# Cross-attention and MoE on eight cores: softmax from scores computed again with keys on partitions

## The edit

The maxima are still taken by VectorE from scores with queries on partitions, now of all eight units, in eight banks. The scores are then computed a second time with keys on partitions, mask matmul included (scoresT), into the bank whose maxima are done. The negated maxima of a sequence are gathered in one tile, as a rounded high part and its remainder, transposed once by TensorE, copied by ScalarE (keep_maxT), and added to the second scores by matmuls against rows of ones (shift). ScalarE then takes one exp of 512 columns per unit, straight into the layout that the product with the values wants, so the probability transposes and their copies are gone. Ten dummy matmuls stand between the waits for the maxima, six before scoresT and four before the two transposes of the maxima; those of the later part are placed anew. VectorE takes part of ScalarE's copies, sequence 0 goes through projection and second normalization ahead of sequence 1's division, and GpSimd takes the inverse deviations and gate powers after five of the nine weights instead of after all.

```diff
@@ -44,8 +44,7 @@
     AHEAD = 2
     UP_PAIRS, ACT_SLOTS = 4, 8
     BIAS_AFTER = 6
-    DVE_SHIFTS = (6,)
-    DVE_KEEPS = (1, 3, 5, 6)
+    SPLIT_FIRST = 5
     ctx = ExitStack()
     with ctx:
@@ -90,9 +89,10 @@
         q_low, k_low = sb("q_low", [P, TOK], f32r), sb("k_low", [P, TOK], f32r)
         q_parts, k_parts = sb("q_parts", [P, GROUPS, TOK], f32r), sb("k_parts", [P, GROUPS, TOK], f32r)
         values = sb("values", [P, NB, HEADS, VC], f32)
-        neg_max = sb("neg_max", [P, UNITS, GROUPS], f32)
-        shifted = sb("shifted", [P, GROUPS, P], f32)
-        prob, probT = sb("prob", [P, 3, GROUPS, P], f32), sb("probT", [P, 2, GROUPS * P], f32)
+        max_rows, max_ones = sb("max_rows", [P, GROUPS], f32), sb("max_ones", [P, GROUPS, P], f32r)
+        maxes, max_high = sb("maxes", [P, NB, P], f32), sb("max_high", [P, NB, STRIPS, GROUPS], f32r)
+        maxT = sb("maxT", [P, NB, P], f32r)
+        probT = sb("probT", [P, UNITS, GROUPS * P], f32)
         o_raw = sb("o_raw", [P, UNITS, P], f32)
         inv_sum, o_norm = sb("inv_sum", [P, UNITS, GROUPS], f32), sb("o_norm", [P, NB, HEADS, DH], f32)
         oT = sb("oT", [P, NB, P], f32)
@@ -124,21 +124,24 @@
             return psum[:, 512 * first:512 * (first + count)].rearrange("p (g t) -> p g t", g=count)[:, :, 0:size]
...
+        PV_FIRST = [512 * 1 + P * u for u in range(4)] + [512 * 2 + P * j for j in range(3)] + [512 * 7]
+        o_psum = [psum[:, first:first + P] for first in PV_FIRST]
+        O_PIECES = ((0, (0, 1, 2, 3)), (1, (4, 5, 6)), (1, (7,)))
+        maxT_psum = [bank(3, 0, P), bank(7, 0, P)]
+        oT_psum, wo_psum = [bank(b, 0, P) for b in (1, 3)], [bank(b, P, D) for b in (1, 3)]
+        xn2T_psum = [bank(b, 0, P) for b in (1, 3)]
         gate_psum = [bank(n, 0, E) for n in (6, 7)]
+        def score_bank(u):
+            return u
+        def exp_bank(u):
+            return 0 if u == UNITS - 1 else u
+        def max_column(b, j, part):
+            return maxes[:, b, :].rearrange("p (j r) -> p j r", j=STRIPS)[:, j, part:2 * GROUPS:2]
         def up_psum(n):
             return bank(n // 2 % UP_PAIRS, TOK * (n % 2), TOK)
@@ -231,16 +237,26 @@
                 pool.wait_ge(s_wh, i + 1)
                 g.tensor_tensor(w_low[:, i, :], w_raw[:, i, 0:F], w_high[:, i, :].bitcast(f32), ALU.subtract).then_inc(s_wl, 1)
+            def ones_for_maxima():
+                pool.wait_ge(s_strip, 1)
+                pairs = ident_strip[:, 0:2 * GROUPS].rearrange("p (g h) -> p g h", h=2)
+                g.tensor_tensor(max_rows[:, :], pairs[:, :, 0], pairs[:, :, 1], ALU.add).then_inc(s_mr, 1)
+                pool.wait_ge(s_mr, 1)
+                g.tensor_copy(max_ones[:, :, :], max_rows[:, :].rearrange("p (g a) -> p g a", a=1).broadcast_to([P, GROUPS, P])).then_inc(s_mo, 1)
             inverse_std(slice(0, NB), 1)
+            ones_for_maxima()
             high_w(0)
             for i in range(E1):
                 if i + 1 < E1:
                     high_w(i + 1)
                 low_w(i)
...
+                if i == SPLIT_FIRST - 1:
+                    inverse_std(slice(NB, NB + 1), 2)
+                    inverse_std(slice(NB + 1, NB + 2), 3)
+                    exp_gate(0)
+                    exp_gate(1)
             def weigh_bias():
                 rows = bd_rows[:, :, :].rearrange("p (a e) d -> p a e d", a=1).broadcast_to([P, NB, E1, D])
@@ -289,25 +305,12 @@
             def exps(u):
...
+                act_e.wait_ge(s_sT, u + 1)
+                a.activation(probT[:, u, :], bank(exp_bank(u)), ACT.Exp).then_inc(s_ex, 1)
+            def keep_maxT(b):
+                act_e.wait_ge(s_mT, b + 1)
+                a.activation(maxT[:, b, :], maxT_psum[b], ACT.Copy).then_inc(s_mc, 1)
             def keep_o(piece):
                 b, units = O_PIECES[piece]
@@ -325,26 +328,21 @@
                 act_e.wait_ge(s_xT2, b + 1)
                 a.activation(f[:, seq(b)], xn2T_psum[b], ACT.Copy).then_inc(s_f, 1)
-            exps(0)
             act_e.wait_ge(s_row, 16)
             a.activation(tanh_gates[:, :], gates, ACT.Tanh).then_inc(s_tanh, 1)
-            for u in range(UNITS):
-                if u + 1 < UNITS:
-                    exps(u + 1)
-                if u not in DVE_KEEPS and u != LAST:
-                    keep_probT(u)
-                if u == 4:
-                    keep_o(0)
-            keep_o(1)
-            keep_last_probT()
-            keep_oT(0)
+            keep_maxT(0)
+            exps(0)
+            exps(1)
+            exps(2)
+            keep_maxT(1)
+            for u in range(3, UNITS):
+                exps(u)
             keep_o(2)
-            keep_o(3)
+            keep_f(0)
             keep_oT(1)
             a.activation(gelu_probe[:, :], tanh_gates[:, 0:1], ACT.Gelu)
             act_e.wait_ge(s_small, 16)
-            keep_f(0)
             keep_f(1)
             def gelu(n):
@@ -421,36 +419,37 @@
             def maxima(u):
                 dve.wait_ge(s_s, u + 1)
...
+                dve.wait_ge(s_mz, 1)
+                v.tensor_reduce(max_column(u // STRIPS, u % STRIPS, 0), bank(score_bank(u)).rearrange("p (g k) -> p g k", g=GROUPS), AX.X, ALU.max,
                                 negate=True).then_inc(s_mx, 1)
...
+            def split_maxima(b):
+                rows = maxes[:, b, :].rearrange("p (j r) -> p j r", j=STRIPS)
+                dve.wait_ge(s_mx, STRIPS * (b + 1))
+                v.tensor_copy(max_high[:, b, :, :], rows[:, :, 0:2 * GROUPS:2]).then_inc(s_mh, 1)
+                dve.wait_ge(s_mh, b + 1)
+                v.tensor_tensor(rows[:, :, 1:2 * GROUPS:2], rows[:, :, 0:2 * GROUPS:2], max_high[:, b, :, :].bitcast(f32), ALU.subtract).then_inc(s_ml, 1)
+            def keep_o(piece):
+                b, units = O_PIECES[piece]
+                first, last = units[0], units[-1]
+                dve.wait_ge(s_pv, last + 1)
+                in_psum = psum[:, PV_FIRST[first]:PV_FIRST[first] + P * len(units)]
+                v.tensor_copy(o_raw[:, first:last + 1, :].rearrange("p u q -> p (u q)"), in_psum).then_inc(s_or_dve, 1)
+            def keep_oT(b):
+                dve.wait_ge(s_oT, b + 1)
+                v.tensor_copy(oT[:, b, :], oT_psum[b]).then_inc(s_oc, 1)
             def divide(n):
...
+                b, units = O_PIECES[n]
                 first, count = units[0], len(units)
                 j = slice(first % STRIPS, first % STRIPS + count)
                 out = o_norm[:, b, :, :].rearrange("p (g j) d -> p j g d", j=STRIPS)[:, j, :, :]
...
+                o = psum[:, PV_FIRST[first]:PV_FIRST[first] + P * count].rearrange("p (u g c) -> p u g c", u=count, g=GROUPS)
+                dve.wait_ge(s_ot, n + 1)
                 v.reciprocal(inv_sum[:, first:first + count, :], o[:, :, :, DH]).then_inc(s_sum, 1)
                 dve.wait_ge(s_sum, n + 1)
                 v.tensor_tensor(out, o[:, :, :, 0:DH], inv_sum[:, first:first + count, :].rearrange("p u (g a) -> p u g a", a=1)
@@ -491,31 +490,26 @@
             low_q(1)
             keep_q_half(0)
             keep_q_half(1)
-            maxima(0)
-            maxima(1)
-            maxima(2)
-            for u in range(UNITS):
-                if u in DVE_KEEPS:
-                    keep_probT(u)
-                if u + 3 < UNITS:
-                    maxima(u + 3)
-                if u + 3 in DVE_SHIFTS:
-                    shift(u + 3)
-                if u == 5:
-                    divide(0)
-            keep_last_probT()
-            divide(1)
-            divide(2)
-            residual(0)
-            norm2_stats(0)
+            for b in range(NB):
+                for j in range(STRIPS):
+                    maxima(STRIPS * b + j)
+                split_maxima(b)
+            keep_o(0)
+            divide(0)
+            keep_oT(0)
             dve.wait_ge(s_tanh, 1)
             for b in range(NB):
                 v.tensor_scalar(weight[:, b, 0:1], tanh_gates[:, 1:2], SHARED_WEIGHT, None, ALU.mult).then_inc(s_shared, 1)
+            residual(0)
+            norm2_stats(0)
+            keep_o(1)
+            normalize2(0)
+            divide(1)
+            divide(2)
             residual(1)
             norm2_stats(1)
-            normalize2(0)
+            split_f(0)
             normalize2(1)
-            split_f(0)
             split_f(1)
             gate_logits(0)
             gate_logits(1)
@@ -678,66 +672,75 @@
             spread_q(0)
             keep_clock(3, into=2)
...
+            def score_parts(b, j, g):
+                own = strip(j)
+                return q_parts[own, g, seq(b)], k_parts[own, g, seq(b)]
+            def scores(b):
                 pe.wait_ge(s_qp_act, b + 1)
                 pe.wait_ge(s_qp_dve, b + 1)
                 if b == 0:
                     pe.wait_ge(s_vc, 1)
                     pe.wait_ge(s_ql, NB)
...
+                units = range(STRIPS * b, STRIPS * (b + 1))
                 for u in units:
...
```

(143 more changed lines are left out.)

16 lines of the change are left out of this document (removed).

## The program it belongs to

```python
x = x + tanh(g_xattn[0]) * xattn(layernorm(x), ctx, ctx, mask, Wq, Wk, Wv, Wo)   # x, ctx: 16 x 128 x 128 f32
x = x + tanh(g_ffn[0]) * ffn(layernorm(x), ...)

def xattn(query, key, value, mask, ...):     # 16 heads of 8 columns
    scores = einsum('bhqd,bhkd->bhqk', q, k) / sqrt(8)
    scores = where(mask, scores, -1e9)
    attn = softmax(scores, axis=-1)
    return (attn @ v, heads joined) @ Wo.T

def ffn(x, ...):                             # 8 experts and a shared one, 128 -> 512 -> 128
    top 2 of sigmoid(x @ gate_w.T + gate_bias), divided by their sum
    gelu(x @ Wu.T + bu) @ Wd.T + bd, weighed and summed; + 0.1 * shared expert
```

## Baseline

| part | value |
|---|---|
| median of 3 runs | 72.68 us (71.76 to 73.67) |
| profiled execution | 71.66 us, span of its slowest core (core 4) 69.7 us |
| spans of the eight cores | 67.7, 66.9, 68.3, 68.2, 69.7, 67.7, 67.5, 67.4 us |
| mean granted TensorE clock of the eight cores | 0.950, 0.974, 0.950, 0.950, 0.927, 0.950, 0.975, 0.975 |
| busy on core 4 | TensorE 60.7, VectorE 30.3, ScalarE 32.1, GpSimd 33.3 us |
| scores begin / first up matmul, core 4 | 12.2 / 37.9 us |
| transposes of a unit (L714), full / half clock | 0.59 / 1.05 us |
| product with the values of a unit (L735), full / half clock | 0.36 / 0.59 us |
| two dummy matmuls (L623), full clock | 0.43 us |
| end of GpSimd's split of the ninth weight | 29.9 us |

### Profiler output for the unedited kernel

One profiled execution on the slowest core, in us unless ns is written; L12 is line 12 of the kernel. 1 busy time (PEld: TensorE's weight loads), 2 busy tenths in 40 slices (PEclk: granted clock), 3 DMA queues, 4 the chain that ended last, 5 costly groups with the idle time before them and its releaser, 6 DMA issues.

```text
span 69.7 us, 1311 instructions; the slowest of 8 cores (66.9 to 69.7 us)
## 1 busy us (share of the span) xinstructions
PE 60.7 (87%) x473; PEld 45.8 (66%) x473; DVE 30.3 (43%) x97; ACT 32.1 (46%) x88; POOL 33.3 (48%) x38
## 2 busy tenths in 40 slices
PE   3999979906999999598954999999999999999960
PEld 1336545405547517464403999999999999999950
DVE  2957672393306404984875101992303030314340
ACT  0702143269942970583741682718172644627100
POOL 4914000397999999910330097029999920000000
PEclk9999999996555558999999999999999999999999
DMA  0739279999998710000000000000000000000011
GB/s 0 203 95 81 61 230 291 353 303 353 364 333 337 323 74 0 0 5 5 9 0 0 0 0 0 0 0 0 9 0 0 0 0 0 0 0 0 0 31 44
DMA packets 2757, 6.11 MB, mean 88 GB/s; under 512 B 560, under 2 KB 1456, under 8 KB 2752
## 3 DMA queue, kind: packets, MB, share of 16 engines
q1 hardware_dynamic: 2432, 5.86, 25.0%
q0 software_dynamic: 32, 0.04, 3.8%
q10 hardware_dynamic: 288, 0.15, 0.8%
HBM read 5.91 MB, written 0.13 MB: 87 GB/s over the span
## 4 chain that ended last, share of the span: by engine, by line
PE 70%; DMA 11%; DVE 7%; ACT 5%; SPq 1%; issue 1%; POOL 1%; ACTq 0%
PE psum L815 23%; DMA wvo<-wvo_in 11%; PE psum L714 7%; PE psum L803 7%; PE psum L805 6%; PE psum L804 6%; PE psum L735 5%; PE psum L691 4%; PE psum L696 4%; ACT prob L300 3%; PE psum L623 2%; DVE neg_max L424 2%; PE psum L675 1%; DVE shifted L433 1%; ACT prob L296 1%
## 5 line engine op out<-in xcount | busy, mean ns | idle before, releaser
L353 ACT ACTIVATE act<-psum,small 128x256 f32<-128x256 f32 x36 | 14.1, 475 | 13.4 <-PE psum L805 13.4
L815 PE MATMUL psum<-w_raw,act 128*128 128x128 f32 x144 | 17.4, 275 | 0.0
L815 PEld LDWEIGHTS psum<-w_raw,act 128*128 128x128 f32 x144 | 16.7, 192 | 0.0
L803 PE MATMUL psum<-f_high,w_high 128*128 128x256 f32 x36 | 10.9, 302 | 1.0 <-DVE f_low L475 1.0
L592 DVE SCALAR_TENSOR_TENSOR moe<-psum,weight,moe 128x128 f32<-128x128 f32 x16 | 5.0, 346 | 15.5 <-PE psum L815 15.5
L232 POOL TENSOR_TENSOR w_low<-w_raw,w_high 128x512 fp32r<-128x512 f32 x9 | 11.3, 1261 | 0.0
L623 PE MATMUL psum<-idle 128*128 128x512 bf16 x29 | 10.1, 475 | 1.1 <-DVE idle L375 1.1
L804 PE MATMUL psum<-f_high,w_low 128*128 128x256 f32 x36 | 10.0, 279 | 0.0
L805 PE MATMUL psum<-f_low,w_high 128*128 128x256 f32 x36 | 10.0, 279 | 0.0
L300 ACT ACTIVATE prob<-psum,neg_max 128x128 f32<-128x128 f32 x28 | 7.8, 402 | 3.9 <-DVE neg_max L424 3.9
L714 PE MATMUL psum<-identf,prob 128*128 128x128 f32 x28 | 6.4, 370 | 3.2 <-ACT prob L300 2.4
(11 more groups left out here) (102 smaller groups left out, 66.1 us busy)
## 6 DMA issues: line engine op xcount, KB each, us to landing
w_raw<-wffn_in SPq DMA_DIRECT2D x9, 512.0 KB, 11.9
bd_rows<-bd_in SPq DMA_DIRECT2D x1, 576.0 KB, 15.0
ctxT<-ctxT_in ACTq DMA_DIRECT2D x1, 128.0 KB, 3.5
x<-x_in SPq DMA_DIRECT2D x1, 128.0 KB, 3.8
wkq<-wkq_in SPq DMA_DIRECT2D x1, 128.0 KB, 3.8
wvo<-wvo_in SPq DMA_DIRECT2D x1, 128.0 KB, 7.7
out<-moe SPq DMA_DIRECT2D x2, 64.0 KB, 1.5
row<-row_in POOLq DMA_DIRECT2D x1, 37.0 KB, 8.0
```

Source lines behind the costliest of these rows:

```text
L353: a.activation(act[:, n % ACT_SLOTS, :], up_psum(n), ACT.Gelu, bias=bu[:, n:n + 1]).then_inc(s_ge, 1)
L803: mm(up_psum(n), w_high[:, i, chunk], f_high[:, :], start=True, stop=False)
L815: last = mm(y_psum(i, b), act[:, (FC * i + c) % ACT_SLOTS, seq(b)], w_raw[:, i, F + P * c:F + P * (c + 1)], start=(c == 0), stop=(c == FC ...
```

## Expected

Attention was taken to set the feed-forward start: first up matmul at 36.0 us plus 31.8 us gives span 67.8; about 1 us for half clock makes 68.8, and 2 us between span and time 70.8 us, range 69.2 to 73.0.

## On the chip

Run time went up by 14.4%.

The changed kernel took 83.73 us, the median of 10 runs (82.28 to 87.02), against 72.61 us for the kernel before beside it (71.19 to 73.92): the ratio is 1.144, with a 95% interval from 1.126 to 1.162. Ratios that stand with an interval compare only those executions of either kernel in which neither a die nor the whole is clearly slower than its fellows, so they are not the quotients of the medians beside them; ratios without an interval are such quotients. The forecast was 70.8 us, range 69.2 to 73.0. The profiled execution took 83.36 us, and its slowest core (core 7) spans 81.6 us.

The account below looks back on a forecast made before the run.

Parts of the forecast that it names:

- The idle 2.0 us of TensorE behind the first scores: TensorE idles 2.04 us for maxima and exps, then its clock halves; second scores were to fill this gap.
- The first step that failed: Attention stage, second scores on TensorE: three second scores with a dummy each take 0.6 us each, ending at 17.3 us.
- the forecast of this stage: Attention, first mask matmul to first up matmul: 23.9 us at full clock, the first up matmul at 36.0 us.
- the second transposed maxima: Attention: ScalarE, after three exps to 20.9 us, waits for these until 23.8 us, then five more exps to 27.0.
- the residual of sequence 1: End of attention on VectorE: starts near 32.5 us instead of 34.41, then 3.5 us to the first up matmul.
- The second step that failed: TensorE clock: all at full clock until 28 us, then perhaps half, costing the slowest core about 1 us.
- the tail: Between 28 and 36 us TensorE is busy about 3.3 of 8 us; half clock may stand where the feed-forward starts.
- The named way to slower: Half clock for 9 us in one core's feed-forward part: 4.5 us more, 74.3 us in all; chance of slower 0.10.
- A smaller term: Feed-forward part, first up matmul to the end: TensorE runs without a break, 31.8 us that the change leaves alone.

## Review

### Why the prediction was wrong

**What the change moves was read rightly.** The idle 2.0 us of TensorE behind the first scores did go, and the clock does not fall there any more: all eight cores are at full clock from 12 to 20 us, where before each had a fall at 14 to 18 us. The rest of the argument needed TensorE to have time to spare in this stage, and it had none.

**The first step that failed is the size of one unit of second scores.** The prediction put a unit with its dummy at 0.6 us, from sixteen first scores in 0.67 us. It took 1.13 us at full clock: 0.32 for the dummy, 0.22 for the mask, 0.59 for four score matmuls. The first scores go round four 32-row strips and sixteen of them take 0.60 us. The second scores of a unit all read one strip, and four of them take 0.59 us. Of these, 0.33 us are three steps of 0.11 us from one weight load to the next in the same strip; sixteen on four strips have the same three steps, side by side. The other 0.26 us lie between the last weight load of a group and the full-array one behind it, for four matmuls as for sixteen. With the second scores of three and four units taken together, the same matmuls in the order of the first scores, twelve or sixteen took 0.59 to 0.60 us as well. The first up matmul came 3.6 us earlier on a core at full clock, 25.4 us behind the first mask matmul where the forecast had 23.9 and the changed kernel 29.1.

The Trainium skill has the mechanism: "TensorE: Matmul & The Clock Gate" (Part 3, The mechanism) lets a weight load run beside matmuls in flight only if its row group is another. The traces agree in kind: first scores ordered strip by strip start 0.074 us apart in the mean instead of 0.023. "TensorEngine Tiling (Array Packing)" of the Trainium skill (Key Properties) says that a change of the tiling mode drains the engine. The trace agrees: a dummy behind narrow matmuls takes 0.32 us of the chain, behind full-array ones 0.22, and taking units together saves five of the eight groups and with them their ends.

Of the 1.5 us by which the forecast of this stage was too low even then, about 0.6 lie ahead of the second transposed maxima (12.2 us behind the first mask matmul instead of 11.6) and 1.0 between them and the residual of sequence 1 (9.7 instead of 8.7 us).

**The second step that failed is the clock.** The prediction let it fall only in the sparse part from 28 us on, for about 1 us of loss. It fell at 21 to 24 us on five of eight cores, with TensorE busy without a gap from 20 us to the fall, and stood at half until 38.7 us on core 7 and until 44 to 45 us on the other four. In thirteen executions 78 of 104 cores had a mean clock below 0.90, and the time is that of the slowest. The cost within one execution: 29.1 us from the scores to the first up matmul on a core that kept the clock, 35.7 us on one that did not.

**The main cause of the 11 us is the second scores issued unit by unit, each unit in one row strip.** It costs about 3.6 us of TensorE time on the critical path, and with it the clock falls to half for 17 to 24 us, which costs 6.5 us more up to the feed-forward part. Taking units together, with nothing else changed, brought the kernel from 83.7 us (72.6 for the kernel before beside it) to 74.9 us (73.9 beside it), and from a ratio of 1.144 to 1.053; in its executions 1 of 32 cores had a mean clock below 0.90. That a TensorE busy without a break is itself the cause is ruled out by the kernel before: on its core 1 TensorE has no gap from 35.0 to 64.5 us, in the feed-forward part, and the clock stays full there. That it falls because a long stretch of one-strip groups is thin work fits the runs with the units one by one, but is argued and not isolated. How much of the fall belongs to which group, and why three of eight cores were spared, is not settled: moving three dummies to the thinnest stretch only moved the fall, and four dummies instead of one still left it on 18 of 48 cores.

**The dummies were not priced as what they are.** The prediction counted them as 0.2 us each. They are what keeps a quarter of the cores at full clock: without them all 32 cores of four executions fell, and the kernel took 83.3 us, no less. With the units taken together, leaving them out took the kernel from 74.9 us (73.9 for the kernel before beside it) to 78.8 us (72.5 beside it). There they fill a wait for the maxima: without them TensorE idled 1.46 to 1.55 us in it on the four cores that lost the clock, 0.53 to 0.90 us on the four that kept it. They cost time as well: the cores that kept the clock without them started the feed-forward part 24.2 to 24.6 us behind the first mask matmul instead of 25.4 to 26.6.

**What was foreseen of the tail held, and hid no gain.** Between 28 and 36 us TensorE is sparse, and in the kernel with units together all eight cores have half clock somewhere in 28 to 40 us. That kernel is still slower than the one before, by 2 to 8% in the interval and by 1.4% in the medians. So the idea as a whole brings no time here even where the attention keeps full clock: its cores need 25.4 us or more for the stage, 24.2 or more without the dummies, and seven of the eight cores of before 23.4 to 23.8. The named way to slower was a half clock in the feed-forward part as long as that of core 4 before (10 us in the trace, 9 in the forecast), 74.3 us; the real one lay in the attention, where the forecast saw the clock as safe.

**A smaller term was put at nothing.** The forecast left the part from the first up matmul to the end as it was, 31.8 us. At full clock it took 32.5 us, in the changed kernel as in the one with units together; the gate of the experts, which now runs on VectorE beside GpSimd's splits of the weights, had become 4.2 us longer.

### What to carry to other kernels

Price small matmuls by the order of their row strips, not by the mean of a dense group. Here a group cost 0.11 us for each step within its fullest strip and 0.26 us once at its end, so four in one strip cost what sixteen on alternating strips do, and interleaving independent units is the repair. Before a stage is made TensorE-bound, ask what clock it will run at; in a program on eight cores one core of eight that loses it sets the time. A dummy matmul is worth its place where it fills a wait, though it costs its time on the cores that would have kept the clock, and it does not replace a dense order.

### What was not expected of the hardware

The clock fell, and stayed at half for 17 to 24 us, though the trace shows TensorE busy without a gap around its fall and behind it (2.00 of 2.00 us in every window from 20 to 30 us on cores 1 and 7; the fall came at 21.3 and 21.6 us). A full busy row is no proof of full clock.

VectorE operations got up to six times longer beside GpSimd's splits of the weights, which now run beside the gate. Core 4 of the kernel with units together, GpSimd first, then VectorE, and the same comparisons in the kernel before, where GpSimd is idle there (timelines):

```profile
44.40 1.32 POOL L238 TENSOR_TENSOR w_low<-w_raw,w_high 128x512 fp32r<-128x512 f32 x1
```

```profile
44.62 1.25 DVE L537 TENSOR_TENSOR ties<-ties,row 128x128 f32<-128x128 f32 x1
...
46.85 0.81 DVE L549 SCALAR_TENSOR_TENSOR sig_top<-rank,sig 128x16 f32<-128x16 f32 x1
47.69 0.17 DVE L553 TENSOR_REDUCE top_sum<-sig_top 128x2 f32<-128x16 f32 x1
47.89 0.99 DVE L557 TENSOR_SCALAR top_sum<-top_sum 128x2 f32<-128x2 f32 x1
```

```profile
44.29 0.29 DVE L543 TENSOR_TENSOR ties<-ties,row 128x128 f32<-128x128 f32 x1
...
45.26 0.17 DVE L555 SCALAR_TENSOR_TENSOR sig_top<-rank,sig 128x16 f32<-128x16 f32 x1
45.47 0.17 DVE L559 TENSOR_REDUCE top_sum<-sig_top 128x2 f32<-128x16 f32 x1
45.67 0.17 DVE L563 TENSOR_SCALAR top_sum<-top_sum 128x2 f32<-128x2 f32 x1
```

The gate, from its first VectorE operation to the first weighed sum, takes 7.4 us (42.05 to 49.47) instead of 3.2 (43.26 to 46.43), and TensorE got a new wait for it, 0.18 to 0.24 us on all eight cores of the kernel with units together. The Trainium skill says that the two engines share a pair of SBUF ports under an exclusive lock ("SBUF — State Buffer", Terms); the durations agree with that, though no run here took the order of GpSimd's work back alone.
